# Expert shares through DRAM instead of TensorE, the gate one chunk sooner, and the first scaling split between two engines

### Which function is being tuned?

```python
x = x + _L0_gnn_ref(_layernorm(x, axis=-1), batch0, edge_index, ...)      # ends in a batch norm: z*g + b
# _L0_ffn_ref, on y = _layernorm(x, axis=-1), x of 10000 x 512, F = 64, E = 8, K = 2:
gate_logits = jnp.einsum('sbd,de->sbe', x, Wg) + bg
weights, selected = jax.lax.top_k(gate_logits, K)
weights = jax.nn.softmax(weights.astype(jnp.float32), axis=-1)
onehot = jax.nn.one_hot(selected, E, dtype=weights.dtype)
comb = jnp.einsum('sbk,sbke->sbe', weights, onehot)
h = jax.nn.relu(jnp.einsum('sbd,edf->sbef', x, W1) + b1)
y = jnp.einsum('sbef,efd->sbed', h, W2) + b2
out = jnp.einsum('sbe,sbed->sbd', comb, y)
hs = jax.nn.relu(jnp.einsum('sbd,df->sbf', x, Ws1) + bs1)
shared = jnp.einsum('sbf,fd->sbd', hs, Ws2) + bs2
out = out + 1.0 / K * shared
```

### What was edited?

The spreading matmuls (`spread`, `pick_expert`) go. The transposed shares are copied to SBUF in f32, written to DRAM by one DMA and read back by two, each spreading its rows over 64 partitions. The matmuls of the gate's chunk and ScalarE's and DVE's work on it (`gate_and_shared`, `shared_rest`) are done in the step before, ahead of its last chunk. The transposes of the combination weights stand behind one output tile instead of two, and DVE's first product behind the third output tile. Of the first group's four tiles, DVE scales two and GpSimd two.

```diff
@@ expert weights, combine_nodes @@
-        self.pick_expert = sb("pick_expert", [P, z.HC, P], F32R)
...
-        nc.gpsimd.memset(pick[0][:], 1.0)
-        po.then(nc.gpsimd.memset(pick[1][:], 1.0))
-        for k in range(2):
-            po.then(nc.gpsimd.affine_select(out=pick[k][:], ...))
...
@@ experts @@
+    of_expert = sb("of_expert", [EXACT + NE, GN])
+    logits_T, comb_T = of_expert[0:NE], of_expert[EXACT:EXACT + NE]
+    share = sb("share", [P, HC, GN])
-    comb = sb("comb", [P, GT, NE])
+    comb = comb_in[:, :, EXACT:EXACT + NE]
...
@@ sync: step calls it behind load_x, load_z and ahead of store(i - 1) @@
+        def spread_shares(i, s):
+            width = sum(group_tiles(z, i))
+            sp.wait_ge(comb_ready, i + 1)
+            sp.dma_start(shares[s, :, 0:width], comb_T[:, 0:width]).then_inc(share_saved, 16)
+            wait_unless_first(sp, product_ready, HC * i)
+            sp.wait_ge(share_saved, 16 * i + 16)
+            for e in range(2):
+                sp.dma_start(share[e * HALF:(e + 1) * HALF, :, 0:width],
+                             shares[s].rearrange("(c e) n -> e c n", e=2)[e, :, 0:width].partition_broadcast(HALF)
+                             ).then_inc(share_loaded, 16)
@@ gpsimd @@
-        scale(0, 0)
+        for tile in range(GT // 2):
+            ins = nc.gpsimd.tensor_tensor(z_in[:, 0, tile, :], z_in[:, 0, tile, :], bn2_rows[:, 0, :], ALU.mult)
+            ins.then_inc(scaled, 1 if tile == 0 else GT - 1)
@@ scalar: the gate's part leaves the top of step @@
+        gate_and_shared(0, 0)
         def step(i, r):
-            act.wait_ge(gate_done, i + 1)
-            nc.scalar.activation(logits_T[:, 0:width], gate_bank[0:NE, 0:width], ACT.Identity, ...)
...
             act.wait_ge(comb_transposed, i + 1)
-            nc.scalar.activation(hid_low[0:COMB, s, SH, 0:width], gate_bank[0:COMB, 0:width], ACT.Copy
+            wait_unless_first(act, share_saved, 16 * i)
+            nc.scalar.activation(comb_T[:, 0:width], gate_bank[EXACT:EXACT + NE, 0:width], ACT.Copy
                                  ).then_inc(comb_ready, 1)
+            nc.scalar.activation(hid_low[0:COMB, s, SH, 0:width], gate_bank[0:COMB, 0:width], ACT.Copy)
...
             if next_group(z, i, 2):
                 layernorm(i + 2, (r + 2) % 4, (0, 1))
+            if more:
+                gate_and_shared(i + 1, 1 - s)
             relu(3)
             hidden_high(3)
@@ vector @@
+        for tile in range(GT // 2, GT):
+            last = nc.vector.tensor_tensor(z_in[:, 0, tile, :], z_in[:, 0, tile, :], bn2_rows[:, 0, :], ALU.mult)
+        o.then(last)
         normalise(0, 0, o)
...
                 dve.wait_ge(relu_ready, HC * i + c + 1)
-                dve.wait_ge(weights_spread, HC * i + c + 1)
+                dve.wait_ge(share_loaded, 32 * i + 32)
...
                 nc.vector.tensor_tensor(product[:, c % 2, 0:width], relu_out[:, c, 0:width],
-                                        spread_bank[:, 0:width], ALU.mult).then_inc(product_ready, 1)
+                                        share[:, c, 0:width], ALU.mult).then_inc(product_ready, 1)
...
-            weigh(0)
             lows(2)
...
             output(i - 1, (r - 1) % 4, 2)
+            weigh(0)
             lows(3)
...
                 shift(i + 2)
+            if more:
+                shared_rest(i + 1, 1 - s)
             weigh(3)
@@ tensor: step @@
-            pe.wait_ge(y_low_ready, count_of(i, len(tiles)))
-            hidden(i, s, SH, gate_bank, gate_done)
-            expert_chunk(i, s, 0)
...
             last.then_inc(logits_back, 1)
+            expert_chunk(i, s, 0)
             transposes(0, 1)
             output(i - 1, 1 - s, 0)
-            output(i - 1, 1 - s, 1)
             pe.wait_ge(comb_in_ready, i + 1)
...
             last.then_inc(comb_transposed, 1)
+            output(i - 1, 1 - s, 1)
             transposes(2)
             expert_chunk(i, s, 1)
-            spread(i, s, 0)
             output(i - 1, 1 - s, 2)
             transposes(3)
             expert_chunk(i, s, 2)
-            spread(i, s, 1)
             output(i - 1, 1 - s, 3)
-            spread(i, s, 2)
+            if more:
+                gate_and_shared(i + 1, 1 - s)
             expert_chunk(i, s, 3)
-            spread(i, s, 3)
```

More of the change, by code:

```diff
@@ L115, in gnn_moe_kernel @@
     zbuf = nc.dram_tensor("zbuf", [z.NG * z.GN, z.D], F32, kind="Internal").ap()
+    shares = nc.dram_tensor("shares", [2, z.NE, z.GN], F32, kind="Internal").ap()
     with ExitStack() as ctx:
@@ L134, in gnn_moe_kernel @@
         with ExitStack() as scope:
-            experts(nc, scope, z, t, bank, ident, bn2_rows, ring, ew, zbuf, out)
+            experts(nc, scope, z, t, bank, ident, bn2_rows, ring, ew, zbuf, shares, out)
 def scan_and_edges(nc, scope, z, t, bank, ident, node_affine, attn_rows, bn1, bias_rows, ring, gsum):
@@ L1107, in combine_nodes @@
     iota_i = sb("iota_i", [P, GT, NE], I32)
-    pick = [sb(f"pick{k}", [COMB, HC, P]) for k in range(2)]
-    no_weight = sb("no_weight", [P, HC * P])
     g2, b2 = sb("g2", [P, DC]), sb("b2", [P, DC])
@@ L1400, in split_low @@
                 dve.wait_ge(e_loaded, 16 * LOADS)
-                dve.wait_ge(tables, 4)
+                dve.wait_ge(tables, 3)
                 nc.vector.tensor_scalar(w_out[:, SH, :], w_out[:, SH, :], w_out_scale[:, 0:1], None, ALU.mult
@@ L1417, in split_low @@
             if i == W_OUT + CH + 1:
-                nc.vector.tensor_scalar(ew.pick_expert[:].rearrange("p c m -> p (c m)"), no_weight[:], 0.0, None,
-                                        ALU.mult)
                 o.then(nc.vector.tensor_copy(ew.expert_no[:], iota_i[:]))
-                o.then(nc.vector.tensor_tensor(ew.pick_expert[0:COMB], pick[0][:], pick[1][:], ALU.add))
         nc.vector.memset(flags[:, :, :, 4:], 0.0)
@@ L1425, in _ @@
         nc.vector.memset(ones2[:], 1.0)
-        nc.vector.memset(no_weight[:], 0.0)
         nc.vector.memset(w_out[:, SH, :], 0.0).then_inc(e_set, 1)
@@ L1537, in in_fours, with experts @@
         step(i, i % 4)
-def experts(nc, scope, z, t, bank, ident, bn2_rows, ring, ew, zbuf, out):
+def experts(nc, scope, z, t, bank, ident, bn2_rows, ring, ew, zbuf, shares, out):
     def sb(name, shape, dt=F32):
@@ L1550, in experts @@
     w_in_high, w_in_low, w_out_high, w_out_low = ew.w_in_high, ew.w_in_low, ew.w_out_high, ew.w_out_low
-    b_hidden, expert_no, pick_expert = ew.b_hidden, ew.expert_no, ew.pick_expert
+    b_hidden, expert_no = ew.b_hidden, ew.expert_no
+    EXACT = COMB
     assert NG % 4 == 0
@@ L1568, in experts @@
     y_high, y_low = sb("y_high", [P, 2, DC, GN], F32R), sb("y_low", [P, 2, DC, GN], F32R)
-    logits_T = sb("logits_T", [NE, GN])
+    of_expert = sb("of_expert", [EXACT + NE, GN])
+    logits_T, comb_T = of_expert[0:NE], of_expert[EXACT:EXACT + NE]
+    share = sb("share", [P, HC, GN])
     top, top_at = sb("top", [P, GT, 8]), sb("top_at", [P, GT, 8], U32)
@@ L1594, in experts @@
               "comb_ready"))
-    hidden_done, relu_ready, weights_spread, product_ready, hid_high_ready, hid_low_ready = map(
-        sem, ("hidden_done", "hidden_relu_ready", "weights_spread", "product_ready",
-              "hid_high_ready", "hid_low_ready"))
+    share_saved, share_loaded = sem("share_saved"), sem("share_loaded")
+    hidden_done, relu_ready, product_ready, hid_high_ready, hid_low_ready = map(
+        sem, ("hidden_done", "hidden_relu_ready", "product_ready", "hid_high_ready", "hid_low_ready"))
     out_done, out_ready = sem("out_done"), sem("out_ready")
     t_bank, hid_bank, out_bank = bank[0:2], bank[2:4], bank[4:6]
-    gate_bank, spread_bank = bank[6], bank[7]
+    gate_bank = bank[6]
     logits_rows = gate_bank[:, 0:GT * NE].rearrange("p (t e) -> p t e", t=GT)
@@ L1644, in step @@
                 load_z(i + 3, (r + 1) % 2)
+            spread_shares(i, r % 2)
             if not isinstance(i, int) or i > 0:
@@ L1716, in high, with gate_and_shared @@
                                      ACT.Copy).then_inc(y_high_ready, 1)
+        def gate_and_shared(i, s):
+            width = sum(group_tiles(z, i))
+            act.wait_ge(gate_done, i + 1)
+            nc.scalar.activation(logits_T[:, 0:width], gate_bank[0:NE, 0:width], ACT.Identity,
+                                 bias=b_hidden[0:NE, SH:CH]).then_inc(logits_ready, 1)
+            wait_unless_first(act, shared_low, i)
+            nc.scalar.activation(shared_relu[HALF:P, 0:width], gate_bank[HALF:P, 0:width], ACT.Relu,
+                                 bias=b_hidden[HALF:P, SH:CH]).then_inc(shared_ready, 1)
+            act.wait_ge(shared_ready, i + 1)
+            nc.scalar.activation(hid_low[HALF:P, s, SH, 0:width], shared_relu[HALF:P, 0:width], ACT.Copy)
+            nc.scalar.activation(hid_high[HALF:P, s, SH, 0:width], shared_relu[HALF:P, 0:width], ACT.Copy
+                                 ).then_inc(shared_high, 1)
         layernorm(0, 0, range(GT))
@@ L1838, in low, with shared_rest @@
```

(12 more changed lines are left out.)

### What does the profiler show before the change?

One profiled execution on the slowest core, in us unless ns is written; L12 is line 12 of the kernel. 1 busy time (PEld: TensorE's weight loads), 2 busy tenths in 40 slices (PEclk: granted clock), 3 DMA queues, 4 the chain that ended last, 5 costly groups with the idle time before them and its releaser, 6 DMA issues. The chain is left out here.

```text
span 1365.0 us, 16645 instructions
## 1 busy us (share of the span) xinstructions
PE 1203.4 (88%) x5315; PEld 827.3 (61%) x5315; DVE 906.1 (66%) x2392; ACT 650.4 (48%) x1050; POOL 632.7 (46%) x509
## 2 busy tenths in 40 slices
PE   5978889999999957777773799999999999999998
PEld 0312477777787821111112588888888888888886
DVE  7576677767677535667657777777766777777632
ACT  3464655555556505566541543444444444444441
POOL 5698466767777532233323443333434433333321
PEclk9999999999999979899985899999999999999999
DMA  9989488778887668999831222222233332222111
GB/s 348 368 313 316 154 216 153 148 142 146 149 159 138 87 140 257 344 340 328 285 140 63 92 93 93 94 93 93 93 121 105 129 107 92 92 92 85 55 56 48
DMA packets 116224, 217.25 MB, mean 159 GB/s; under 512 B 14650, under 2 KB 19798, under 8 KB 116145
## 3 DMA queue, kind: packets, MB, share of 16 engines
q1 hardware_dynamic: 98224, 173.72, 36.9%
q0 software_dynamic: 17920, 42.61, 17.1%
HBM read 133.69 MB, written 82.62 MB: 158 GB/s over the span
## 5 line engine op out<-in xcount | busy, mean ns | idle before, releaser
L1684 POOL TENSOR_TENSOR hid_low<-work,hid_high 128x512 fp32r<-128x512 f32 (+1 forms) x80 | 107.8, 1348 | 365.6 <-ACT hid_high L1735 365.6
L468 POOL DMA_INDIRECT gsum<-arena,scatter_at x80 | 128.4, 1605 | 86.1 <-issue 85.8
L1986 PE MATMUL bank<-y_high,w_in_high 128*128 128x512 f32 (+1 forms) x400 | 160.0, 400 | 1.4 <-DVE y_low L1835 1.4
L2027 PE MATMUL bank<-w_out_high,hid_high 128*128 128x512 f32 (+1 forms) x395 | 157.6, 399 | 0.7 <-issue 0.7
L1986 PE MATMUL bank<-y_high,w_in_low 128*128 128x512 f32 (+1 forms) x400 | 156.7, 392 | 0.0
L1986 PE MATMUL bank<-y_low,w_in_high 128*128 128x512 f32 (+1 forms) x400 | 156.6, 391 | 0.0
L1486 PE MATMUL bank<-ring,ones 128*1 128x512 f32 (+1 forms) x158 | 85.9, 629 | 47.6 <-DVE ring L1386 47.6
L1282 POOL TENSOR_TENSOR square_sum<-square_sum,z_square 128x512 f32<-128x512 f32 x39 | 59.8, 1534 | 146.3 <-ACT z_square L1314 146.3
L1008 PE MATMUL bank<-w_high,sum_high 128*128 128x512 f32 x320 | 124.8, 390 | 1.1 <-DVE w_low L826 1.1
L1008 PE MATMUL bank<-w_high,sum_low 128*128 128x512 f32 x320 | 125.3, 392 | 0.0
L1008 PE MATMUL bank<-w_low,sum_high 128*128 128x512 f32 x320 | 125.3, 391 | 0.0
(11 more groups left out here) (269 smaller groups left out, 2773.3 us busy)
## 6 DMA issues: line engine op xcount, KB each, us to landing
ring<-in_x SPq DMA_DIRECT2D x55, 1024.0 KB, 9.7
gsum<-zeros SPq DMA_DIRECT2D x20, 1056.0 KB, 12.9
sum_in<-gsum SPq DMA_DIRECT2D x19, 1056.0 KB, 7.7
out<-ring SPq DMA_DIRECT2D x19, 1024.0 KB, 4.3
zbuf<-ring SPq DMA_DIRECT2D x17, 1024.0 KB, 5.4
ring<-zbuf SPq DMA_DIRECT2D x17, 1024.0 KB, 7.6
dst_row<-in_dst SPq DMA_DIRECT2D x39, 128.0 KB, 4.2
ring<-in_x SPq DMA_DIRECT2D x3, 512.0 KB, 3.4
```

Of the source, the lines that this page charges most:

```text
L468: nc.gpsimd.indirect_dma_start(gsum[:, :], bass.IndirectOffsetOnAxis(ap=scatter_at[:, j % 4, b:b + 1], axis=0), rows_out[:, j % 4, b, :], ...
L1684: nc.gpsimd.tensor_tensor(hid_low[:, s, c, 0:width], product[:, c % 2, 0:width], hid_high[:, s, c, 0:width], ALU.subtract).then_inc(hid_lo ...
L1986: last = nc.tensor.matmul(psum[:, 0:width], w[:, k, c * P:(c + 1) * P], m[:, s, k, 0:width], start=(k == 0 and m is y_high and w is w_in_h ...
L2027: last = nc.tensor.matmul(out_bank[tile % 2][0:n, :], m[:, s, k, at], w[:, k, :], start=(k == SH and m is hid_high), stop=(k == order[-1] ...
```

### How long did it take before?

| | |
|---|---|
| time, median of 3 runs | 1371.55 us (1369.75 to 1372.62) |
| the profiled execution's own time | 1366.8 us |
| its span | 1365.0 us |
| PE busy | 1203.4 us (88%) |
| DVE busy | 906.1 us (66%) |
| ACT busy | 650.4 us (48%) |
| POOL busy | 632.7 us (46%) |

### What happened to the run time?

The kernel now needs 5.9% more time.

| | before | after |
|---|---|---|
| time, median | 1370.65 us (1365.73 to 1372.62) | 1451.86 us (1443.39 to 1454.9) |
| ratio | | 1.0589 (95% interval 1.0544 to 1.0633) |
| profiled span | 1365.0 us | 1441.6 us |

The change makes the kernel slower by 81 us. The loss is in the expert stage. The start of DVE's last write of the combination weights marks each group. Over the 14 groups from the third to the seventeenth a group took 30.57 us before and takes 35.01 us now, 62 us in all. Another 11 us are lost up to the third group, and 3 us behind the seventeenth. Together that is the 76.6 us between the two profiled spans; the profiled execution of the changed kernel was its fastest, so the medians lie further apart.

A forecast was written before the change was run, and what follows sets the result against it. It took TensorE as the limit of the expert stage. Weights 2.2 us late less 0.93 made 1.25 us a group, 22 us over 18 groups; less 3 at the start, added to 1371.55, about 1390 us (range 1353 to 1410).

The forecast's parts named there:

- TensorE is the limit, and four matmuls less give 0.93 us a group: Expert stage: TensorE busy without a gap; removing four matmuls saves 0.93 us a group, about 17 us over 18 groups.
- GpSimd's scaling lies over DVE's small instructions and makes the weights late: Choice of experts: DVE instructions wait for GpSimd's 5.53 us scaling, so the weights come about 1.6 to 3 us late.
- the prediction's way to the other side: Choice of experts: DVE's small instructions slip between GpSimd's, TensorE does not wait; about 1352 us, chance of faster 0.3.
- weights "about 1.6 to 3 us late", "taken at 2.2 us": TensorE's wait for combination weights, with scaling ending 9 to 10.5 us in; less 0.93, a group costs 1.25 us more.
- I expect no wait for the shares.: Shares' way through DRAM: two DMA hops have roughly 10 us until the first weighting, so no wait.
- Save about 3 us at the start.: Start of the stage: splitting the first scaling and the earlier gate should save about 3 us.

### Why was the prediction wrong?

It forecast slower, by 19 us, for the right first reason; the loss was 81 us, and the time lay above its range. Point by point:

- **TensorE is the limit, and four matmuls less give 0.93 us a group.** The matmuls did go, but TensorE stopped being the limit, and the saving was covered by the loop that took its place. Even with the scaling held back and the gate back in its place a group took 30.35 us in place of 30.57.
- **GpSimd's scaling lies over DVE's small instructions and makes the weights late.** This was right, and it is the main cause of the outcome. With GpSimd's scaling held back until the weights are written, and nothing else altered, the changed kernel took 1384.1 us in place of 1451.9: 68 of the 81 us. DVE's small instructions did not slip between GpSimd's, as the prediction's way to the other side had it. The two compares fell from 2.42 to 0.30 us. The loads of x and z still landed in the same stretch, so they are not what slows DVE. The Trainium skill, "SBUF — State Buffer", section "Who interferes with whom", says that a DVE instruction with two SBUF inputs contends with a GpSimd instruction that reads SBUF, that the loser is blocked and does not share, and that DMA does not contend with a compute engine; the trace agrees, with 0.96 to 1.3 us for two-input instructions that take 0.15 to 0.2 us alone, and 0.30 us for two of them while the loads landed.
- **The term that was mis-sized: weights "about 1.6 to 3 us late", "taken at 2.2 us".** The wait was 3.4 us a group. The sum let the weights come with the end of GpSimd's scaling, 9 to 10.5 us behind the last chunk's end, against 7.4 us for TensorE. The scaling did end at 10.4 us (1076.34 us, the chunk's last matmul at 1065.95). But all four scaling instructions held up DVE's, so a run of small ones was still to come, and they put the weights another 1.2 us later.
- **The step that was missing: what the wait does to TensorE's clock.** The sum priced a wait as its own length. Behind a wait of 3.27 us the granted clock was 0.54 for the next 3.5 us, near the lower of its two levels (1.2 and 2.4 GHz), and transposes and one output tile took 1.8 us more in such a group. It happened in 8 of 14 groups, so it cost about 0.9 us a group. With the wait filled by 14 matmuls that nothing reads the clock stayed at 1.00, a group took 34.11 us in place of 35.01, and the kernel took 1438.2 us, 14 us less. The Trainium skill, "TensorE: Matmul & The Clock Gate", Part 1, has this gate: the clock depends on how busy the array has been; the rows here agree, 1.00 with the wait filled and 0.54 behind the empty one. Why the same wait left the clock at 1.00 in the other 6 groups, no run shows.
- **A second wait was missing: ScalarE's.** The gate's chunk now comes ahead of the last chunk, but its relu stands in ScalarE's order behind the layer norm of the group two ahead, which needs DVE's third product and the statistics. TensorE waited 0.9 us for it in each group. Putting the gate back as well as holding the scaling back brought the time from 1384.1 to 1366.7 us. Most of that was not this wait. In two groups DVE had stood 5.4 us where the loop of four groups begins again, and these two and the ones behind them made up 12 us of the gain; the steady groups gained only 0.1 to 0.2 us each. So the wait costs little where the scaling is held back. What it costs under the collision was not measured by itself: with the gate put back alone the kernel took 1423.6 us, 28 less than the changed one, since the contention was still there.
- **"I expect no wait for the shares."** In the changed kernel this held, with about 2 us to spare: from the transposes to the product it took 12.4 us, where the two DMAs need 10.3. But the low clock had stretched that way; in the groups at a clock of 1.00 it was 11.0 us, near the "roughly 10 us" of the prediction, and with both edits made DVE waited for the shares in two groups behind the first (0.6 us at most). With the second output tile put back ahead of the transposes, DVE waited 2.4 to 3.0 us for them in each of 15 groups and the time stayed at 1450.5 us.
- **"Save about 3 us at the start."** This failed. In the first group no output tiles lie between the weights and the product, so the way through DRAM is bare: one DMA of 1.47 us, then a load of 6.98 us. DVE's first product came at 772.9 us, against 767.9 before. The split of the first scaling gave 0.5 us (38.5 us in place of 39.0 from the batch norm's rows to the first weights), as DVE's own 2.37 us for two tiles lay on the path. The third group's weights came 11 us late, and still 4.9 us late with the scaling held back and the gate put back, so the collision has its part in the 11.

The prediction saw the collision and then treated the rest of the pipeline as it was. What it left out is that the moved work closed a loop: weights, output tile, chunk, output tile, DVE's first product, statistics, layer norm on ScalarE, gate's relu, choice of experts, weights. In the changed kernel that loop takes 33.9 us, or 35.2 to 36.5 where the clock fell, in the kernel with both edits 30.3 us, and each microsecond in it counts for every group. That the last 0.5 us of wait come from the place of DVE's first product behind the third output tile is read from the chain alone; no kernel with only that product moved was run.

### What carries over to other kernels?

Before work is moved earlier on one engine, look at what the other engines do at that time: here the choice of experts had run mostly behind GpSimd's scaling, and moved under it it became 3.7 us longer than with the scaling held back. Price a new wait on TensorE with the low clock that can follow it, here in 8 of 14 groups. And where a matmul is replaced by a way through DRAM, ask for about 10 us of other work between the two ends in every group, the first one included.

### What did the runs show of the hardware?

- A small DVE instruction (128x32 or 128x4, both inputs in SBUF) under a run of GpSimd tensor_tensor instructions of about 1.25 us each waited for the end of the one that was running, however small it was: 0.96 to 1.3 us in place of 0.15 to 0.2. `max` and `max_index` on PSUM were not slowed beside it: before the change they ran under the scaling (1056.68 to 1062.21 us), and from 1059.69 us on four `max` took 0.38 us and each `max_index` 0.17. A `tensor_scalar` with one SBUF input (`weight<-ratio`) waited as well, 1.28 us.
- Behind waits of the same length (3.24 to 3.27 us) TensorE's granted clock was 0.50 to 0.63 in six groups and 1.00 in six others.
- At both returns of the loop of four groups DVE stood 5.2 to 5.6 us with no releaser before its first instruction, in four of the kernels. With the scaling held back this cost 12 us with what followed. Before the change DVE waited at this place in every group, 4.0 us for ScalarE, and no longer at the two returns, so nothing shows there. The cause of the stall stays open.
- Eight rows of DRAM spread over 128 partitions (1 MB, in two DMAs of 512 KB): each took 6.1 us (median, 4.9 to 7.2) from issue to landing, behind a first DMA of 16 KB that took 1.5 us.
